# Loading whole 20 KB feature rows and transposing them in place, in a two-sided feature transform

## The edit

The load buffers become two of 160 KB per partition, one per side, that hold half of a side: four row tiles of all 5120 features. A transfer brings one whole row tile (128 runs of 20 KB); only the last of the four units comes in ranges of 80, 40, 20, 10 and 10 blocks. VectorE transposes each tile onto itself. TensorE multiplies 128 columns at a time, and the load buffer is free only once the unit's products are done. The weight tiles of all 160 blocks are laid out once. The loops of the engines are written out, and eight bias products become two.

```diff
-        raw = [sb(f"raw{u}", [P, TILES, UNIT_F]) for u in range(STEP_UNITS)]
-        turned = [sb(f"turned{t}", [P, BLOCKS, TILES, Q]) for t in range(T_SLOTS)]
-        w_diag = [sb(f"w_diag{s}", [P, BLOCKS, NQ, 2, OUT1]) for s in range(STEP_CHUNKS)]
+UNITS = SIDES * 2
+RANGES = ((0, 80), (80, 40), (120, 20), (140, 10), (150, 10))
+        raw = [sb(f"raw{s}", [P, HALF_T, FEATURES]) for s in range(SIDES)]
+        w_diag = sb("w_diag", [P, BLOCKS, NQ, 2, OUT1])
...
+            for unit in range(UNITS - 1):
+                side, half = unit % SIDES, unit // SIDES
+                for t in range(HALF_T):
+                    if unit >= SIDES and t == 0:
+                        sp.wait_ge(unit_done, unit - SIDES + 1)
+                    sp.dma_start(raw[side][:, t], feats[side][:, half * HALF_T + t]).then_inc(
+                        loaded[unit * HALF_T + t], 16)
...
+            sp.wait_ge(unit_done, UNITS - SIDES)
+            for i, (first, blocks) in enumerate(RANGES):
+                part = slice(first * Q, (first + blocks) * Q)
+                for t in range(HALF_T):
+                    sp.dma_start(raw[1][:, t, part], feats[1][:, HALF_T + t, part]).then_inc(
+                        tail_loaded[i * HALF_T + t], 16)
...
-                return nc.vector.transpose(dst.rearrange("p b t r -> p t b r"),
-                                           src.rearrange("p t (b f) -> p t b f", f=Q))
+            def turn(side, t, first, blocks):
+                part = raw[side][:, t, first * Q:(first + blocks) * Q]
+                return nc.vector.transpose(part, part)
...
+            def multiply(unit, first, blocks, last=False):
+                side, half = unit % SIDES, unit // SIDES
                 for b in range(first, first + blocks):
                     j = b % NQ
+                    done = nc.tensor.matmul(
+                        acc[side][j * Q:(j + 1) * Q, half * HALF_T * Q:(half + 1) * HALF_T * Q],
+                        w_diag[:, b].rearrange("p q s o -> p (q s o)"),
+                        raw[side][:, :, b * Q:(b + 1) * Q],
+                        start=False, stop=last and b >= first + blocks - NQ)
+                return done
...
+            for unit in range(UNITS - 1):
+                pe.wait_ge(tiles_turned, unit * TURNS + HALF_T)
+                multiply(unit, 0, BLOCKS // 2)
+                pe.wait_ge(tiles_turned, (unit + 1) * TURNS)
+                multiply(unit, BLOCKS // 2, BLOCKS // 2, last=unit == UNITS - SIDES).then_inc(unit_done, 1)
```

More of the change, by code:

```diff
@@ L33 @@
 N = TILES * Q
-CHUNKS = 8
-UNIT_F = FEATURES // CHUNKS
-BLOCKS = UNIT_F // Q
+BLOCKS = FEATURES // Q
 SIDES = 2
 HALF_T = TILES // 2
[L40 to L50, removed]
+UNITS = SIDES * 2
+RANGES = ((0, 80), (80, 40), (120, 20), (140, 10), (150, 10))
+ADD_W = 3
+W_SPLIT = 8
+W_BLOCKS = BLOCKS // W_SPLIT
 GROUPS = NQ
@@ L57 @@
 C_SEL, C_MASK, C_OFF, C_REST, C_L2W, C_L2B, C_END = np.cumsum([0, Q, PAIRS, 1, 1, 1, 1]).tolist()
-R_SIGN, R_EYE, R_L1W, R_STM, R_FTB, R_L1B, R_END = np.cumsum([0, P, HID, P, N, Q, P]).tolist()
+R_SIGN, R_EYE, R_L1W, R_STM, R_FTB, R_L1B, R_END = np.cumsum([0, P, HID, P, N, P, P]).tolist()
 def lay_out_parameters(stm, ft_b, l1_w, l1_b, l2_w, l2_b):
@@ L95, in sem @@
             return ctx.enter_context(nc.semaphore(name))
-        raw = [sb(f"raw{u}", [P, TILES, UNIT_F]) for u in range(STEP_UNITS)]
-        turned = [sb(f"turned{t}", [P, BLOCKS, TILES, Q]) for t in range(T_SLOTS)]
-        w_rows = sb("w_rows", [Q, BLOCKS, Q])
-        w_cols = sb("w_cols", [Q, BLOCKS, CHUNKS, OUT1])
-        w_diag = [sb(f"w_diag{s}", [P, BLOCKS, NQ, 2, OUT1]) for s in range(STEP_CHUNKS)]
+        raw = [sb(f"raw{s}", [P, HALF_T, FEATURES]) for s in range(SIDES)]
+        w_rows = sb("w_rows", [Q, W_BLOCKS * Q])
+        w_cols = sb("w_cols", [Q, W_BLOCKS, OUT1, W_SPLIT])
+        w_diag = sb("w_diag", [P, BLOCKS, NQ, 2, OUT1])
         cols = sb("cols", [P, C_END])
         rows = sb("rows", [HID, R_END])
-        zero_row = sb("zero_row", [1, Q])
         one_row = sb("one_row", [1, N])
@@ L120, in evaluate @@
         p_y = ps("p_y", [P, 512])
-        loaded = [sem(f"loaded{h}") for h in range(2 * STEP_UNITS)]
-        tail_loaded = [sem(f"tail_loaded{i}") for i in range(len(TAIL))]
+        loaded = [sem(f"loaded{k}") for k in range((UNITS - 1) * HALF_T)]
+        tail_loaded = [sem(f"tail_loaded{k}") for k in range(len(RANGES) * HALF_T)]
         w_in = sem("w_in")
@@ L126, in evaluate @@
         cols_in = sem("cols_in")
-        rows_set = sem("rows_set")
+        row_set = sem("row_set")
         diag_zeroed = sem("diag_zeroed")
@@ L130, in evaluate @@
         w_ready = sem("w_ready")
-        halves_turned = sem("halves_turned")
-        t_free = sem("t_free")
+        tiles_turned = sem("tiles_turned")
+        tail_turned = sem("tail_turned")
+        unit_done = sem("unit_done")
         stm_spread = sem("stm_spread")
@@ L148, in evaluate @@
         stored = sem("stored")
+        TURNS = HALF_T + 1
         block = ctx.enter_context(nc.Block())
@@ L153, in _ @@
         def _(sp):
[L154 to L161, removed]
@@ L164, in _ @@
[L164 to L175, removed]
@@ L176, in _ @@
[L176 to L183, removed]
+            for unit in range(UNITS - 1):
[5 more added lines that the diff above has]
+                        loaded[unit * HALF_T + t], 16)
+                    if unit == 0 and t == 0:
+                        sp.dma_start(w_rows[:], ft_w.rearrange("o (c f) -> (o c) f", c=W_SPLIT)).then_inc(w_in, 16)
+                        sp.dma_start(rows[:], param_rows).then_inc(rows_in, 16)
+                        sp.dma_start(cols[:], param_cols).then_inc(cols_in, 16)
@@ L190, in _ @@
         def _(pool):
[L191 to L194, removed]
+            nc.gpsimd.memset(one_row[:], 1.0).then_inc(row_set, 1)
+            nc.gpsimd.memset(w_diag[:], 0.0).then_inc(diag_zeroed, 1)
             pool.wait_ge(mix_ready, 2)
@@ L201, in _ @@
         def _(act):
[L202 to L208, removed]
-            act.wait_ge(w_turned, 1)
[L210 to L218, removed]
+            act.wait_ge(diag_zeroed, 1)
+            act.wait_ge(w_turned, 1)
+            for q in range(NQ):
+                diag = w_diag[q * Q:(q + 1) * Q, :, q].rearrange("p (c b) s o -> p c b s o", c=W_SPLIT)
+                for s in range(2):
+                    nc.scalar.copy(diag[:, :, :, s], w_cols[:].rearrange("p b o c -> p c b o")).then_inc(w_ready, 1)
+            act.wait_ge(unit_done, 3)
             nc.scalar.copy(w_sums[:], acc[0][:, 0:N]).then_inc(w_copied, 1)
@@ L223, in _ @@
             dve.wait_ge(w_in, 16)
-            nc.vector.transpose(w_cols[:].rearrange("p b c o -> p (b c o)"),
-                                w_rows[:].rearrange("p b f -> p (b f)")).then_inc(w_turned, 1)
+            nc.vector.transpose(w_cols[:].rearrange("p b o c -> p (b o c)"), w_rows[:]).then_inc(w_turned, 1)
             dve.wait_ge(cols_in, 16)
@@ L241, in _ @@
                                     ALU.mult).then_inc(l2_ready, 1)
-            def turn(u, first, blocks, tile, tiles):
-                src = raw[u][:, tile:tile + tiles, first * Q:(first + blocks) * Q]
-                dst = turned[u % T_SLOTS][:, first:first + blocks, tile:tile + tiles]
-                return nc.vector.transpose(dst.rearrange("p b t r -> p t b r"),
-                                           src.rearrange("p t (b f) -> p t b f", f=Q))
[L250 to L267, removed]
+            def turn(side, t, first, blocks):
+                part = raw[side][:, t, first * Q:(first + blocks) * Q]
+                return nc.vector.transpose(part, part)
+            for unit in range(UNITS - 1):
+                for t in range(HALF_T):
+                    dve.wait_ge(loaded[unit * HALF_T + t], 16)
+                    if t < HALF_T - 1:
+                        turn(unit % SIDES, t, 0, BLOCKS).then_inc(tiles_turned, 1)
+                    else:
+                        turn(unit % SIDES, t, 0, BLOCKS // 2).then_inc(tiles_turned, 1)
+                        turn(unit % SIDES, t, BLOCKS // 2, BLOCKS // 2).then_inc(tiles_turned, 1)
+            for i, (first, blocks) in enumerate(RANGES):
+                for t in range(HALF_T):
+                    dve.wait_ge(tail_loaded[i * HALF_T + t], 16)
+                    turn(1, t, first, blocks).then_inc(tail_turned, 1)
             dve.wait_ge(b_summed, 1)
@@ L281, in _ @@
         def _(pe):
-            pe.wait_ge(rows_set, 2)
+            pe.wait_ge(row_set, 1)
             pe.wait_ge(rows_in, 16)
             for side in range(SIDES):
[L286 to L291, removed]
+                nc.tensor.matmul(acc[side][:, 0:N], rows[0:1, R_FTB:R_FTB + P], one_row[:], start=True, stop=False)
             nc.tensor.matmul(p_stm[:, 0:N], rows[0:NQ, R_SIGN:R_SIGN + P], rows[0:NQ, R_STM:R_STM + N],
@@ L299, in _ @@
```

(25 more changed lines are left out.)

## What the kernel has to compute

```python
w = jnp.einsum('bf,of->bo', wfts, ft_w) + ft_b
b = jnp.einsum('bf,of->bo', bfts, ft_w) + ft_b
acc = stm * jnp.concatenate([w, b], axis=1) + (1.0 - stm) * jnp.concatenate([b, w], axis=1)
l1_x = jnp.clip(acc, 0.0, 1.0)
l2_x = jnp.clip(jnp.einsum('bi,oi->bo', l1_x, l1_w) + l1_b, 0.0, 1.0)
return jnp.einsum('bi,oi->bo', l2_x, l2_w) + l2_b
```

## Where the time went without the edit

| | before |
|---|---|
| median time | 121.4 us |
| span of the profiled execution (its own share of a run) | 119.6 us |
| VectorE busy | 93.9 us, 78% |
| TensorE products busy | 64.7 us, 54% |
| weight loads busy | 30.5 us, 25% |
| data moved | 42.13 MB in 23403 packets, 352 GB/s over the span |
| the load queue's share of 16 DMA engines | 96.5% |
| chain that ended last | DMA 63%, sync queue 21%, VectorE 10%, TensorE 2% |
| mean granted TensorE clock | 0.760 |

### One profiled run, no edit

One profiled execution on the slowest core, in us unless ns is written; L12 is line 12 of the kernel. 1 busy time (PEld: TensorE's weight loads), 2 busy tenths in 40 slices (PEclk: granted clock), 3 DMA queues, 4 the chain that ended last, 5 costly groups with the idle time before them and its releaser, 6 DMA issues.

```text
span 119.6 us, 1712 instructions
## 1 busy us (share of the span) xinstructions
PE 64.7 (54%) x706; PEld 30.5 (25%) x706; DVE 93.9 (78%) x48; ACT 12.0 (10%) x34; POOL 2.4 (2%) x9
## 2 busy tenths in 40 slices
PE   0048019554858290928268431937077593996561
PEld 0025004222322130605032211504032331551140
DVE  0023999999988889988888888998888887997931
ACT  0029100000131300000400300001202200010000
POOL 5000000000000000000000000000000000020000
PEclk9999999996785959687555996579855555569955
DMA  3999999999999999999999999999999999999500
GB/s 46 388 390 396 396 396 397 396 398 390 396 396 396 392 396 396 396 396 397 396 395 395 393 397 396 396 397 397 395 395 393 394 370 356 337 286 291 152 0 1
DMA packets 23403, 42.13 MB, mean 352 GB/s; under 512 B 832, under 2 KB 9024, under 8 KB 23400
## 3 DMA queue, kind: packets, MB, share of 16 engines
q1 hardware_dynamic: 23400, 42.08, 96.5%
HBM read 42.07 MB, written 0.00 MB: 352 GB/s over the span
## 4 chain that ended last, share of the span: by engine, by line
DMA 63%; SPq 21%; DVE 10%; PE 2%; issue 2%; DVEq 0%
DMA raw<-bfts 34%; DMA raw<-wfts 29%; SPq L158 19%; DVE turned L247 9%; PE acc L305 1%; SPq L167 1%; PE p_x L347 1%; PE p_x L330 0%; DVE mixed L270 0%; SPq L169 0%; PE p_y L351 0%; SPq L170 0%; DVE y_out L277 0%; SPq L171 0%; DVE x L275 0%
## 5 line engine op out<-in xcount | busy, mean ns | idle before, releaser
L247 DVE STREAM_TRANSPOSE turned<-raw 128x2560 f32<-128x2560 f32 (+4 forms) x39 | 90.8, 2353 | 11.3 <-DMA raw<-bfts 5.7
L305 PE MATMUL acc<-turned,w_diag 128*32 128x256 f32 (+2 forms) x664 | 59.2, 522 | 43.8 <-DVE turned L247 43.7
L305 PEld LDWEIGHTS acc<-turned,w_diag 128*32 128x32 f32 x664 | 27.1, 145 | 75.5 <-DVE turned L247 38.9
L206 ACT COPY w_diag<-w_cols 32x160 f32 (+1 forms) x32 | 10.3, 322 | 73.5 <-PE acc L305 72.9
L224 DVE STREAM_TRANSPOSE w_cols<-w_rows 32x640 f32<-32x640 f32 x1 | 0.8, 833 | 7.4 <-DMA w_rows<-ft_w 7.4
L288 PE MATMUL acc<-one_row,rows 1*32 1x256 f32 x4 | 1.9, 622 | 7.7 <-DMA rows<-param_rows 7.7
L198 POOL TENSOR_TENSOR mixed<-w_sums,mix 128x256 f32<-128x256 f32 x1 | 0.7, 729 | 103.6 <-ACT w_sums L219 103.6
L229 DVE TENSOR_SCALAR mix<-p_stm,cols 128x256 f32<-128x256 f32 x1 | 0.5, 484 | 2.7 <-PE p_stm L293 2.7
L288 PEld LDWEIGHTS acc<-one_row,rows 1*32 1x32 f32 x4 | 0.5, 152 | 8.1 <-issue 8.1
L206 ACT ACT_TABLE_LOAD x1 | 1.3, 1283 | 8.3 <-DVE w_cols L224 8.3
L288 PE MATMUL acc<-one_row,zero_row 1*32 1x256 f32 x12 | 1.9, 629 | 0.0
(11 more groups left out here) (17 smaller groups left out, 5.2 us busy)
## 6 DMA issues: line engine op xcount, KB each, us to landing
raw<-wfts SPq DMA_DIRECT2D x16, 1280.0 KB, 16.5
raw<-bfts SPq DMA_DIRECT2D x13, 1280.0 KB, 16.8
raw<-bfts SPq DMA_DIRECT2D x3, 512.0 KB, 7.3
raw<-bfts SPq DMA_DIRECT2D x2, 640.0 KB, 13.3
raw<-bfts SPq DMA_DIRECT2D x3, 256.0 KB, 5.3
raw<-bfts SPq DMA_DIRECT2D x2, 128.0 KB, 4.5
w_rows<-ft_w SPq DMA_DIRECT2D x1, 80.0 KB
cols<-param_cols SPq DMA_DIRECT2D x1, 26.0 KB, 5.2
```

Source lines behind the costliest of these rows:

```text
L206: nc.scalar.copy(w_diag[s][q * Q:(q + 1) * Q, :, q], w).then_inc(w_ready, 1)
L247: return nc.vector.transpose(dst.rearrange("p b t r -> p t b r"), src.rearrange("p t (b f) -> p t b f", f=Q))
L305: last = nc.tensor.matmul(acc[side][j * Q:(j + 1) * Q, tile * Q:(tile + tiles) * Q], w_diag[s][:, b].rearrange("p q a o -> p (q a o)"), tu ...
```

## A guess before measuring

The prediction took the loads to bound the kernel where the change acts, with VectorE as runner-up and then co-limiter. Its terms were 121.4 - 6.5 + 0.2 = 115.1 us; it predicted 115.3 us, range 112.2 to 121.0.

## On the chip

The kernel now needs 4.9% less time.

The changed kernel takes 115.72 us (median; 114.7 to 116.74) against 121.41 us: the ratio is 0.951, with a 95% interval of 0.9462 to 0.9559. One of its four executions, the one of 116.74 us, counts as slow, and the ratio leaves it out.

A forecast was written before the change was run, and what follows sets the result against it.

The forecast's parts named there:

- the length of the runs: In the loads: 20 KB runs move at about 430 GB/s, 6.1 us per row tile, against 397 GB/s at 2560 bytes.
- Landing of the last whole tile: In the loads: twelve whole tiles after a start at 2.9 us land by about 77 us, against 84 at today's rate.
- VectorE as the co-limiter: VectorE's transposes: 5.5 us per tile, one tile behind the loads, the last transpose ending at 107.6 us against 114.1.
- the last quarter: VectorE's transposes of the last unit in small pieces: 24.7 us.
- The closing chain: The steps after the last transpose: grows by 0.2 us.
- The sum: Whole kernel: 121.4 - 6.5 + 0.2 = 115.1 us, with 115.3 us given as the predicted time.
- Buffers freed only by products: A unit's load waits for 160 products; unit 0 is done by 49 us, before the queue runs dry at 52.
- Halving the columns: TensorE's products of 128 columns take half of 0.43 to 0.85 us per four blocks, 8.5 to 17 us per unit.
- The rival for slower: TensorE's short products don't halve: at 0.50 us per four blocks they end at 120, time 127 us; chance of slower 0.16.
- The denser runs: TensorE: denser runs of products should bring the high clock after their first 6 us.

## Review

### Why the prediction was right

**The main cause: the length of the runs.** The changed kernel reads 20 KB at a time instead of 2560 bytes, and the load rate rises from 396 to 426 to 428 GB/s. With the runs of the twelve whole tiles cut back to 2560 bytes, the rate fell to 396 GB/s and the time went back to 122.15 us; with the same number of transfers but 10 KB runs it was 423 GB/s and 116.47 us. The prediction had worked out about 430 GB/s from two rates of the kernel before, 397 GB/s at 2560-byte runs and 288 GB/s at 512-byte runs, as 10 ns per run beside 27.4 GB/s on each of 16 engines. That step held. The Trainium skill, "DMA: Bandwidth & Descriptors", section "Bandwidth", gives 425 GB/s for a 16 MB load on one core, through another kind of queue; the trace agrees, with 426 to 428 GB/s.

**Landing of the last whole tile.** The prediction put it at 77.4 us; it came at 78.94 us. The pace of 6.1 us per tile was right. The first 12 us were slower (396, 414 and 381 GB/s in the second to fourth slice), which by the missing bytes is some 0.7 us; where the rest went was not traced. The forecast had a slip of its own: 2.9 us and twelve times 6.1 us make 76.1 us, and no row stands for the other 1.3 us.

**VectorE as the co-limiter.** The prediction had the transposes end at 107.6 us; they ended at 107.04 us. A whole tile cost 5.51 us, as forecast from 1.04 ns per element. VectorE was behind the loads at the end, but not by the forecast sum: the last quarter, the last unit with its five ranges, took 22.5 us behind the last whole tile (28.10 less 5.57), where 24.7 us were forecast. The estimate charged each instruction its fixed part in full. The 22 transposes from 78.94 us would add up to 29.9 us by their mean durations (6 x 2.813, 4 x 1.472, 4 x 0.810 and 8 x 0.481), yet they end after 28.10 us: queued transposes overlap a little. The late landing (1.5 us) and the short last quarter (2.2 us) nearly cancelled, so the half microsecond between forecast and measurement is luck.

```profile
L199 DVE STREAM_TRANSPOSE raw<-raw 128x2560 f32<-128x2560 f32 x10 | 27.6, 2813 | 1.0 <-DMA raw<-wfts 0.6 <-DMA raw<-bfts 0.4
...
L199 DVE STREAM_TRANSPOSE raw<-raw 128x1280 f32<-128x1280 f32 x4 | 5.6, 1472 | 0.0
...
L199 DVE STREAM_TRANSPOSE raw<-raw 128x320 f32<-128x320 f32 x8 | 3.2, 481 | 0.0
L199 DVE STREAM_TRANSPOSE raw<-raw 128x640 f32<-128x640 f32 x4 | 3.0, 810 | 0.0
```

**The closing chain, the term that was mis-sized.** The prediction said, from no row, that "the closing chain grows by 0.2 us". From the last transpose to the end of the span it took 5.5 us before (119.6 less 114.1) and takes 6.8 us now (113.8 less 107.0), 1.3 us more. TensorE is late: the mixing of the sums waits 2.38 us for it instead of 0.56, 1.8 us more, of which the steps behind the mixing give back 0.5 us. The prediction had costed the products and their clock, but not what written-out code does. TensorE's idle stretches lie exactly 128 matmul records, or a multiple of 128, apart (108 + 20, then 128, then 128), and with each record's weight load that is 256 instructions; the instruction queue moved 10 packets of 16 KB against 3 in the kernel before. In the trace each of the six stretches ends 1.4 to 1.5 us after such a packet has landed: that of 94.74 to 95.81 us, for one, stands before the products that go on at 97.30 us. With the products put into loops, the same number of them, all these stretches went, the mixing waited 0.95 us and the time was 114.29 us, 1.0 us less by the ratios to the kernel before, with intervals that just touch. The Trainium skill, "Runtime: NRT & Kernel Launch", section "Instruction fetch mechanics", says that instructions are refilled in blocks of 16 KiB (256 instructions) while the current ones execute, and that the cost of crossing a block is mostly hidden. The spacing agrees; hidden it is not here, with stretches of up to 2.1 us. That the stretches wait for the loading is shown by their spacing, by the packets and by the loops; why a refill starts no sooner, some 2.5 us before the products go on, was not tested.

**The sum.** The terms add up to 115.1 us, and the forecast says 115.3; the prediction gives no reason for the difference. That 115.72 us came so close owes something to luck, since the errors of the landing, the last quarter and the closing chain partly cancel. The rate and VectorE's part, which carry the gain, were right as mechanisms.

**Buffers freed only by products.** The transposed data stay in the load buffers, so the load of a unit (half of one side, 160 products) waits for the products of an earlier one. The prediction had unit 0's products done by 49 us, before the load queue runs dry at 52 us. The next load was issued at 46.1 us, and no idle time of VectorE behind a load is over 0.83 us: right.

```profile
46.10 2.71 SPq L139 DMA_DIRECT2D raw<-wfts  x4
```

**Halving the columns.** The rival for slower was that products of 128 columns would still cost 0.50 us per four blocks. They cost 0.24 us in the fast stretches (108 records in 3.25 us), and the last 320 records took 13.9 us (95.47 to 109.39), 0.35 us per four blocks with all stretches. The denser runs did bring the clock up, as forecast: in the run of products from 57.42 us the granted clock was 0.50 up to 63 us and 1.00 from 64 us to its end, in that from 81.84 us 0.50 up to 87 us and 1.00 from 88 us. The mean over the span rose from 0.760 to 0.88, but it also counts the time before the first block product, which came at 33.66 us instead of 17.64 and reads 1.00.

**What keeps the gain from being larger.** Half as much VectorE work in the last unit's first range left the time at 115.89 us; dropping that range's products gave 114.91 us; both together gave 113.17 us. At the end VectorE and TensorE each stand close behind the loads, so relieving one shows the other.

### What to carry to other kernels

Where loads run at a flat rate below what long runs would give, two rates at two run lengths from the same trace give the fixed cost per run, and with it the rate at any other length; that estimate was good to 2% here, at 10 and 20 KB. Then ask which engine is next: VectorE had 5.5 us of work per 6.1 us of load, and its transposes waited for loads only 4.2 us in all, so once they have begun a still higher rate could buy no more than that. And code without loops had a price here on an engine with short instructions: count the instructions, and look for idle stretches at equal distances in them.

### What the runs showed of the hardware

- Transposing 32x32 blocks onto themselves costs no more than into another buffer: 2.81 us per 128x2560 in place (5.51 us per 128x5120) against 2.84 us with a strided destination.
- TensorE stood still every 256 instructions, or at multiples of that, for 0.3 to 2.1 us in the changed kernel (5.5 us in all), each time until 1.4 to 1.5 us after a 16 KB instruction packet had landed; in loops, with three instruction packets instead of ten, not at all. The total differs between executions: 9.4 us in the one with less VectorE work, 3.7 us in the one with both cuts.
- The granted clock read 1.00 during the first block products of either kernel, yet they were slow: in the kernel before, 40 records from 17.64 us took 4.13 us, near the 4.49 us of 40 records from 60.89 us, where it read 0.50; in the changed kernel 212 records from 33.66 us took 0.33 us per four blocks, the 108 behind them 0.24.
- Small loads queued behind more bytes land later: the parameter rows came at 10.2 us behind 2.6 MB of 20 KB runs, at 10.9 us behind 2.6 MB of 2560-byte runs, and at 7.7 us behind 1.3 MB in the kernel before; so the bytes ahead of them set it here, and not the length of the runs. The transposes began at 14.49 us instead of 12.02. VectorE had caught up with the loads by 42 us, so this cost nothing here.
